# Second block: another order of heads in the channels, fewer key transfers, x1 in two buffers, and turns elsewhere in the order

### Which function is being tuned?

```python
def attention(xw, w_qkv, b_qkv, w_proj, b_proj):
    qkv = jnp.einsum('bhwc,cd->bhwd', xw, w_qkv) + b_qkv
    qkv = qkv.reshape(Bw, N, 3, HEADS, HEAD_DIM)
    q, k, v = (qkv[:, :, 0], qkv[:, :, 1], qkv[:, :, 2])
    q = q * (1.0 / jnp.sqrt(jnp.float32(HEAD_DIM)))
    attn = jnp.einsum('bnhd,bmhd->bhnm', q, k)
    attn = jax.nn.softmax(attn, axis=-1)
    out = jnp.einsum('bhnm,bmhd->bnhd', attn, v).reshape(Bw, h, w, DIM_OUT)
    return jnp.einsum('bhwc,cd->bhwd', out, w_proj) + b_proj
...
xn = layernorm(x, g1, b1)
windows, Hp, Wp = window_partition(xn, WS)
attn_out = window_unpartition(attention(windows, w_qkv, b_qkv, w_proj, b_proj), WS, Hp, Wp, H, W)
x = shortcut + attn_out
h = layernorm(x, g2, b2)
h = jax.nn.gelu(jnp.einsum('bhwc,cd->bhwd', h, w_fc1) + b_fc1, approximate=False)
h = jnp.einsum('bhwc,cd->bhwd', h, w_fc2) + b_fc2
return x + h
```

### What was edited?

Query and key channels are laid out by turns: within a band of 32, even rows hold one head and odd rows the other. The weights and biases are laid out so in the set-up (twelve small bias loads in place of one, and more vector steps). A head's keys are then every second row, so that two transfers with a step of two rows take the place of six. `x1` has two buffers, and `residual` waits for the readers of two groups back. TensorE's list turns the first probabilities ahead of the keys and the last ahead of the queries, turns x behind the values, and turns x1 between the two halves of fc2. ScalarE copies x behind the values, and GpSimd adds x1's constant row after two of the four scalings.

```diff
--- before.py
+++ after.py
@@ -1021,7 +1021,7 @@
         total_of = sb('total', [128, 2, 2 * heads])
         inv_total = sb('inv_total', [128, 2, 2 * heads])
         mixedT = sb('mixedT', [DIM + 1, 2, NT])
-        x1 = sb('x1', [TT, PAIRS, DIM])
+        x1 = sb('x1', [TT, 2, PAIRS, DIM])
         x1_res = sb('x1_res', [TT, 4, PAIRS, DIM])
         x1T_high = sb('x1T_high', [DIM, NT], F32R)
         x1T_low = sb('x1T_low', [DIM, NT], F32R)
@@ -1044,6 +1044,7 @@
         setup = ExitStack()
         with setup:
             b_proj = setup.enter_context(nc.sbuf_tensor(f'{cfg.name}_b_proj', [128, DIM], F32))
+            w_turns = setup.enter_context(nc.sbuf_tensor(f'{cfg.name}_w_turns', [DIM, 2 * DIM], F32))
             s_zero = did['setup_zeroed']
             s_par = did['setup_loaded']
             s_vec = did['setup_vector']
@@ -1051,14 +1052,24 @@
             s_act = did['setup_scalar']
             loads = []
 
+            def by_turns(a):
+                return a.rearrange('c (b d j) -> c b d j', b=BANDS, j=J)
+
+            def heads_apart(a):
+                return a.rearrange('c (b j d) -> c b d j', b=BANDS, j=J)
+
             def column(a):
                 return a.rearrange('(c o) -> c o', o=1)
 
             def every_row(a, n):
                 return a.rearrange('(o c) -> o c', o=1).broadcast_to([128, n])
-            loads += [(ident[:, :], const['ident']), (w_fc1[:, :], par['fc1_w']), (w_fc2[:, :, :], par['fc2_w'].rearrange('(c p) n -> p c n', p=128)), (w_qkv[0:DIM, :], par['qkv_w']), (w_proj[0:DIM, :], par['proj_w']), (b_qk[:, :], par['qkv_b'][0:2 * DIM].rearrange('(t c) -> c t', t=2)), (b_v[:, :], column(par['qkv_b'][2 * DIM:3 * DIM])), (b_fc1[:, :], par['fc1_b'].rearrange('(c p) -> p c', p=128)), (row_fc2[:, :], every_row(par['fc2_b'], DIM))]
+            loads += [(ident[:, :], const['ident']), (w_fc1[:, :], par['fc1_w']), (w_fc2[:, :, :], par['fc2_w'].rearrange('(c p) n -> p c n', p=128)), (w_qkv[0:DIM, :], par['qkv_w']), (w_proj[0:DIM, :], par['proj_w']), (b_v[:, :], column(par['qkv_b'][2 * DIM:3 * DIM])), (b_fc1[:, :], par['fc1_b'].rearrange('(c p) -> p c', p=128)), (row_fc2[:, :], every_row(par['fc2_b'], DIM))]
             loads += [(norm_par[:, n:n + 1], column(par[k])) for n, k in enumerate(['g1', 'b1', 'g2', 'b2'])]
             loads += [(b_proj[:, :], every_row(par['proj_b'], DIM))]
+            for band in range(BANDS):
+                for j in range(J):
+                    first = 32 * band + j * D
+                    loads += [(b_qk[32 * band + j:32 * band + 32:J, t:t + 1], column(par['qkv_b'][t * DIM + first:t * DIM + first + D])) for t in range(2)]
             with nc.Block() as block:
 
                 @block.sync
@@ -1094,6 +1105,9 @@
                     def split(high, low, whole):
                         step(nc.vector.tensor_copy(high, whole))
                         step(nc.vector.tensor_tensor(low, whole, high.bitcast(F32), ALU.subtract))
+                    for t in range(2):
+                        side = slice(t * DIM, (t + 1) * DIM)
+                        step(nc.vector.tensor_copy(by_turns(w_turns[:, side]), heads_apart(w_qkv[0:DIM, side])))
                     dve.wait_ge(s_mul, 1)
                     step(nc.vector.tensor_tensor(b_qk[:, :], b_qk[:, :], psT[0:DIM, 0:2], ALU.add))
                     step(nc.vector.tensor_scalar(b_qk[:, 0:1], b_qk[:, 0:1], D ** (-0.5), None, ALU.mult))
@@ -1102,7 +1116,9 @@
                     step(nc.vector.tensor_scalar(w_qkv[0:DIM, :], w_qkv[0:DIM, :], norm_par[:, 0:1], None, ALU.mult))
                     step(nc.vector.tensor_scalar(w_qkv[0:DIM, 0:DIM], w_qkv[0:DIM, 0:DIM], D ** (-0.5), None, ALU.mult))
                     step(nc.vector.tensor_scalar(w_fc1[:, :], w_fc1[:, :], norm_par[:, 2:3], None, ALU.mult))
-                    split(w_qk_high[:, :], w_qk_low[:, :], w_qkv[0:DIM, 0:2 * DIM])
+                    for t in range(2):
+                        side = slice(t * DIM, (t + 1) * DIM)
+                        split(by_turns(w_qk_high[:, side]), by_turns(w_qk_low[:, side]), heads_apart(w_qkv[0:DIM, side]))
                     split(w_fc1_high[:, :], w_fc1_low[:, :], w_fc1[:, :])
                     step(nc.vector.tensor_copy(scr[0:DIM, 0:128], bcast(b_v[:, 0:1], 1, 128)[:, :, 0]))
                     dve.wait_ge(s_mul, 2)
@@ -1112,12 +1128,14 @@
                 def _(pe):
                     pe.wait_ge(s_par, 16 * len(loads))
                     pe.wait_ge(s_zero, 1)
-                    for n in range(3):
-                        nc.tensor.matmul(psT[0:DIM, n:n + 1], w_qkv[0:DIM, n * DIM:(n + 1) * DIM], norm_par[:, 1:2], start=True, stop=True)
+                    pe.wait_ge(s_vec, 2)
+                    for n in range(2):
+                        nc.tensor.matmul(psT[0:DIM, n:n + 1], w_turns[:, n * DIM:(n + 1) * DIM], norm_par[:, 1:2], start=True, stop=True)
+                    nc.tensor.matmul(psT[0:DIM, 2:3], w_qkv[0:DIM, 2 * DIM:3 * DIM], norm_par[:, 1:2], start=True, stop=True)
                     for c in range(CHUNKS):
                         last = nc.tensor.matmul(psT[:, 3 + c:4 + c], w_fc1[:, c * 128:(c + 1) * 128], norm_par[:, 3:4], start=True, stop=True)
                     last.then_inc(s_mul, 1)
-                    pe.wait_ge(s_vec, 12)
+                    pe.wait_ge(s_vec, 16)
                     nc.tensor.matmul(psM[:, 0, 0:DIM], scr[0:DIM, 0:128], w_proj[0:DIM, :], start=True, stop=True).then_inc(s_mul, 1)
 
         def dma_total(parity, upto):
@@ -1127,7 +1145,7 @@
             return 0 if isinstance(g, int) and g < 0 else dma_total(parity, g // 2 + 1)
 
         def spread_total(g):
-            return 0 if isinstance(g, int) and g < 0 else 16 * BANDS * J * (g + 1)
+            return 0 if isinstance(g, int) and g < 0 else 16 * J * (g + 1)
 
         with nc.Block() as block:
             s_load = [did['x_loaded_even'], did['x_loaded_odd']]
@@ -1152,10 +1170,8 @@
                 def spread(n, parity):
                     sp.wait_ge(did['k_hat'], upto(n))
                     sp.wait_ge(did['scored'], upto(n - 2, 1, 2))
-                    for band in range(BANDS):
-                        for j in range(J):
-                            rows = slice(32 * band + j * D, 32 * band + (j + 1) * D)
-                            sp.dma_start(k_heads[rows, parity, j, :], k_hat[rows, :]).then_inc(did['k_spread'], 16)
+                    for j in range(J):
+                        sp.dma_start(k_heads[j:DIM:J, parity, j, :], k_hat[j:DIM:J, :]).then_inc(did['k_spread'], 16)
 
                 def store(n, parity):
                     sp.wait_ge(did['x2'], upto(n))
@@ -1265,13 +1281,14 @@
                             side = slice(c * 128, (c + 1) * 128)
                             product(psM[:, bank, 0:NT], w_fc1_high[:, side], w_fc1_low[:, side], x1T_high[:, :], x1T_low[:, :]).then_inc(did['fc1_made'], 1)
 
-                    def output(d, bank):
+                    def output(d, h, bank):
                         if exists(g + d, groups):
                             pe.wait_ge(did['hid'], upto(g + d, CHUNKS - 1, CHUNKS))
-                            for p in range(PAIRS):
+                            for p in (2 * h, 2 * h + 1):
                                 for c in range(CHUNKS):
                                     last = nc.tensor.matmul(psM[0:TT, bank, p * DIM:(p + 1) * DIM], hid[:, c, p * TT:(p + 1) * TT], w_fc2[:, c, :], start=c == 0, stop=c == CHUNKS - 1)
-                            last.then_inc(did['fc2_made'], 1)
+                            if h == 1:
+                                last.then_inc(did['fc2_made'], 1)
 
                     def turn_x(d):
                         if exists(g + d, groups):
@@ -1292,21 +1309,22 @@
                             last.then_inc(did['x1_turned'], 1)
 
                     scores(0)
+                    turn_probs(-1, 2)
                     free(('hid', -4, 1, CHUNKS), ('x2', -5), ('v_heads', 0), ('k_hat', 0))
                     keys(1, A)
-                    turn_probs(-1, 2)
+                    turn_probs(-1, 3)
                     free(('hid', -4, 2, CHUNKS), ('x1', -3), ('q_hat', 0))
                     queries(1, B)
-                    turn_probs(-1, 3)
-                    turn_x(2)
                     mix(-1)
                     free(('k_hat', 1), ('hid', -4, 1, CHUNKS), ('x2', -5), ('v_heads', 0))
                     values(1, A)
+                    turn_x(2)
                     free(('q_hat', 1), ('hid', -4, 2, CHUNKS), ('x1', -3))
                     project(-2, B)
+                    free(('v_heads', 1), ('k_hat', 1), ('hid', -4, 1, CHUNKS), ('x2', -5))
+                    output(-4, 0, A)
                     turn_x1(-3)
-                    free(('v_heads', 1), ('k_hat', 1), ('hid', -4, 1, CHUNKS), ('x2', -5))
-                    output(-4, A)
+                    output(-4, 1, A)
                     free(('x1', -2), ('q_hat', 1), ('hid', -4, 2, CHUNKS))
```

(20 more changed lines are left out.)

### Where does the old version spend its time?

How to read it: one execution, slowest core, us unless ns; L and a number is a source line. 1 busy time by engine, 2 the same in 40 slices (tenths; PEclk the granted TensorE clock), 3 DMA queues, 4 the chain that set the end, 5 groups by cost and what they waited for, 6 DMA issues and landing times. The chain is left out here.

```text
span 7534.4 us, 313308 instructions
## 1 busy us (share of the span) xinstructions
PE 7125.2 (95%) x110894; PEld 5485.8 (73%) x110894; DVE 6291.5 (84%) x13110; ACT 6293.5 (84%) x11444; POOL 5480.2 (73%) x6349
## 2 busy tenths in 40 slices
PE   7999999999999999999999968999999999998998
PEld 4777777777777777777777757777777777777777
DVE  5888888888888888888888857887887887887886
ACT  5999999999999999999999957777777777777776
POOL 3777777777777777777777756776776776776775
PEclk9999999999999999999999979999999999999999
DMA  0111111111111111111111111111111111111111
GB/s 21 30 29 30 30 30 29 29 30 30 30 29 30 30 30 30 29 30 30 30 29 30 29 24 36 41 42 40 41 41 40 41 41 40 41 41 40 42 41 34
DMA packets 379978, 252.67 MB, mean 34 GB/s; under 512 B 284184, under 2 KB 359704, under 8 KB 378520
## 3 DMA queue, kind: packets, MB, share of 16 engines
q1 hardware_dynamic: 378522, 233.09, 12.6%
HBM read 78.64 MB, written 77.07 MB: 21 GB/s over the span
## 5 line engine op out<-in xcount | busy, mean ns | idle before, releaser
L879 POOL TENSOR_TENSOR swin_score<-swin_score,swin_top 113x588 f32<-113x588 f32 x1024 | 1204.6, 1176 | 741.0 <-DVE swin_top L751 740.3
L1546 POOL TENSOR_TENSOR plain_prob<-plain_prob,plain_inv_total 128x384 f32<-128x384 f32 x784 | 635.0, 831 | 671.6 <-DVE plain_inv_total L1459 671.6
L622 ACT ACTIVATE swin_probT<-swin_ps_probs 128x339 f32<-128x339 f32 x2048 | 924.4, 451 | 196.1 <-PE swin_ps_probs L479 176.1
L479 PE MATMUL swin_ps_probs<-swin_ident,swin_prob 113*128 113x113 f32 x6144 | 991.2, 270 | 7.1 <-ACT swin_probT L622 7.1
L479 PEld LDWEIGHTS swin_ps_probs<-swin_ident,swin_prob 113*128 113x128 f32 x6144 | 667.8, 141 | 355.1 <-issue 321.6
L746 DVE TENSOR_TENSOR swin_score<-swin_ps_scores,swin_bias_tab 113x588 f32<-113x588 f32 x1024 | 777.2, 759 | 173.9 <-PE swin_ps_scores L469 172.6
L751 DVE TENSOR_REDUCE swin_top<-swin_score 113x12 f32<-113x588 f32 x1024 | 769.1, 751 | 0.2
L628 ACT ACTIVATE swin_prob<-swin_score 113x588 f32<-113x588 f32 x1024 | 719.2, 702 | 5.8 <-POOL swin_score L879 2.9
L1344 ACT ACTIVATE plain_hid<-plain_ps_dense,plain_b_fc 128x512 f32<-128x512 f32 x588 | 404.3, 688 | 340.1 <-PE plain_ps_dense L1193 322.1
L782 DVE SCALAR_TENSOR_TENSOR swin_x<-swin_y,swin_y_rstd,swin_x_res 98x96 f32<-98x96 f32 x1024 | 603.1, 646 | 0.8 <-POOL swin_y_rstd L897 0.7
L493 PEld LDWEIGHTS swin_ps_mixed<-swin_probT,swin_v_heads 128*32 128x32 f32 x24576 | 422.5, 109 | 223.2 <-issue 145.8
(11 more groups left out here) (185 smaller groups left out, 21081.0 us busy)
## 6 DMA issues: line engine op xcount, KB each, us to landing
swin_k_heads<-swin_k_hat SPq DMA_DIRECT2D x1024, 36.8 KB
plain_x_in<-between_blocks SPq DMA_DIRECT2D x784, 48.0 KB, 2.2
plain_k_heads<-plain_k_hat SPq DMA_DIRECT2D x1176, 32.0 KB, 2.0
out_dram<-plain_x SPq DMA_DIRECT2D x784, 48.0 KB
swin_x_in<-in_x SPq DMA_DIRECT2D x224, 136.5 KB
between_blocks<-swin_x SPq DMA_DIRECT2D x224, 136.5 KB
swin_x_in<-in_x SPq DMA_DIRECT2D x224, 19.5 KB
between_blocks<-swin_x SPq DMA_DIRECT2D x224, 19.5 KB
```

The costliest lines, as they stand in the source:

```text
L479: last = nc.tensor.transpose(psP[:, n * QT:(n + 1) * QT], prob[0:QT, p, 2 * hp:2 * hp + 2, :].rearrange('p h k -> p (h k)'), ident[0:QT, 0 ...
L622: nc.scalar.activation(to, psP[:, 0:3 * QT], ACT.Copy).then_inc(did['probT'], 1)
L879: nc.gpsimd.tensor_tensor(view, view, bcast(top[0:QT, p % 2, :], 2, WIN), ALU.subtract).then_inc(did['shifted'], 1)
L1546: nc.gpsimd.tensor_tensor(pair, pair, bcast(inv_total[0:QT, p // 2, p % 2 * heads:(p % 2 + 1) * heads], 2, WIN), ALU.mult).then_inc(did['p ...
```

### How long did it take before?

| | |
|---|---|
| time, median of 3 runs | 7529.35 us (7528.52 to 7531.7) |
| the profiled execution's own time | 7536.2 us |
| span of its profile | 7534.4 us |
| mean granted TensorE clock | 0.987 |
| busy: TensorE (PE) | 7125.2 us (95%) |
| busy: VectorE (DVE) | 6291.5 us (84%) |
| busy: ScalarE (ACT) | 6293.5 us (84%) |
| busy: GpSimd (POOL) | 5480.2 us (73%) |

### What happened to the run time?

Faster: a run takes 2.8% less time than it did.

| | before | after |
|---|---|---|
| median time | 7529.84 us (4 runs, 7528.52 to 7531.7) | 7319.27 us (4 runs, 7314.53 to 7324.22) |
| ratio to before, 95% interval | | 0.9720 (0.9703 to 0.9737) |
| span of the profile | 7534.4 us | 7322.4 us |

A forecast was written before the change was run, and what follows sets the result against it. With the x1 loop opened, TensorE was taken as the next limit at 14.4 us a group: 7529 less 155 (196 groups times 0.79 us) plus 8 for set-up gives 7382 us, range 7335 to 7455 us.

The forecast's parts named there:

- The loop over x1: Second block: moments, GpSimd's constant row, then the vector engine's add into the single x1 fill the whole 15.20 us period.
- That the second buffer alone frees 1.1 us of the loop: At the x1 add: the projection it reads ended at 6014.74, so a second x1 buffer alone frees about 1.1 us.
- TensorE's floor, 14.4 us a group: Next limit in the second block: TensorE busy 13.83 us of a group, plus 0.55 us of idle time left.
- the matmul row's 0.75: TensorE's idle wait for the normalised x ahead of its turn, 0.75 us a group, to vanish with x turned behind the values.
- The key transfers: SyncE's key loads per group: two should take about 1.3 us where six took 3.77, landing ahead of the earlier scores.
- The cover of the copies: TensorE's list: queries cover the copy before the mix; fc2's 1.4 us covers two 0.6 us copies, perhaps 0.1 us short.
- The set-up: Before the groups: eleven more small loads and four more vector steps cost about 8 us.

### Why was the prediction right in its direction and too small in its size?

**The main cause.** The kernel before went round in a loop of engines, not at the pace of one of them. Its 15.20 us a group were 8.46 us from the vector engine's moments to the add into the single x1, which waited for GpSimd's last use of it, and 6.74 us from there to the next moments. The change takes that loop away and shortens the ones behind it. With one x1 buffer put back, all else changed, the kernel took 7527.4 us, 1.0003 of before: without the second buffer there is no gain. But with the two buffers alone it took 7469.1 us, a quarter of the gain. Directly behind stood loops that pass through TensorE's list: moments, normalised x, turn, mix, values, projection, fc2, result, moments, 14.86 us; and a second by way of the normalised x1, its turn and the whole of fc2, 14.87 us. Turning x behind the values takes the mix and the values out of the first, and turning x1 between the halves of fc2 gives the second 1.4 us. With x turned early again the changed kernel took 7528.7 us, with x1 turned early again 7469.6 us, with six key transfers again 7415.8 us, and as it is 7319.3 us. These worths don't add up (they come to over 660 us, for a gain of 210), because the longest loop alone sets the period. The new places of the turned probabilities and of GpSimd's constant row were not put back by themselves, so what they are worth is not shown.

**The loop over x1: right.** I named it from the 2.49 us that the vector engine waited ahead of the x1 add, which ended 0.14 us after GpSimd's constant row, and the kernel with all else changed and one buffer, 7527.4 us, shows it as the limit. The profile's chain that ended last is no witness for it. Before, it was GpSimd's work and "issue" time, with the vector engine at 0%, though 6.74 us of each round of the loop are the vector engine's; and with two buffers and x turned early, where another loop of 15.22 us was the limit, it was GpSimd's work and "issue" time again ("issue" 51.3% of the chain in 34 us before, 51.5% in 32 us there).

**That the second buffer alone frees 1.1 us of the loop: right for that loop, not for the kernel.** Alone it brought the period from 15.20 to 14.86 us. I took TensorE's busy row for the next limit and did not follow the other loops. In the sum this did no harm, since the turns' new places opened them too.

**TensorE's floor, 14.4 us a group: the step that failed, a term that was mis-sized.** It was 13.83 us of busy time, taken as fixed work, and 0.55 us of idle time. Measured were 13.32 and 0.78 us, together 14.10 us. The busy row shrank by 0.51 us a group with the same products. It was not the clock: over five groups with a granted clock of 1.00 in both kernels the row was busy for 13.99 us a group before and 13.38 us after (stretch and length, then busy us of PE, PEld, DVE, ACT and POOL, the granted clock, the DMA share and GB/s):

```profile
6007.44:6083.43 75.99, 69.93 (x992) 54.82 (x977) 62.02 (x172) 56.40 (x96) 53.98 (x70) 1.00 0.18 41
```

```profile
6001.36:6071.86 70.50, 66.91 (x982) 54.10 (x976) 62.51 (x172) 56.34 (x96) 54.04 (x70) 1.00 0.18 45
```

The row counts each product to its modelled end, and behind the last one ahead of a stop no next product overlaps that end. The projection shows it, with the same eight products: before, it was busy for 1.13 us from 6013.61, and after 0.12 us of idle time the next product began at 6014.86; now the next product begins 0.87 us after its first (6006.78 to 6007.65). Those are 0.26 us of the difference (1.13 against 0.87); the rest was not taken apart. The weight loads' busy time is a steadier measure: 1147.74 us in 1600 us before, 10.90 us a group at 15.20, and 1143.76 in 1500 us after, 10.75 us at 14.10. The Trainium skill, page Perfetto Trace Analysis, section Identifying the Most-Contended Engine, has it that matmul busy share is a poor measure of how near a kernel is to TensorE's limit, and that the share of weight loads is one of two to take instead. This case's traces agree: the matmul row moved by 3.7% with unchanged work, the loads by 1.4%. Had I used the idle row of the weight loads ahead of the turn of x (95.8 us in 1500 us, 0.97 us a group) for the wait and not the matmul row's 0.75, part of the difference would have been seen.

The whole miss is in this term: 196 groups times the 0.30 us between 14.40 and 14.10 are 59 us, of the 63 us by which the gain was larger than forecast. By the timeline, 196 times the 1.09 us between 15.20 and 14.11, less 6.6 us of set-up, are 207 us of the 210.6 measured.

**The key transfers: right, but worth more than I said.** They took 1.24 us where about 1.3 was forecast. I counted nothing for them. With six transfers the changed kernel took 7415.8 us: the scores waited for the last of them 77 times in 1500 us, 68.7 us in all, and about half of the loss lies in 20 groups in which TensorE's granted clock was lower after such a wait, in one of them 0.50 (1.2 GHz) for some 3 us. With two x1 buffers and the old orders the number of transfers made no difference (7469.1 and 7471.6 us). There too the six came late in half of the groups (35.2 us of waiting in 1500 us), but without that wait TensorE waited longer for the normalised x, in the loop that set the period.

**The cover of the copies: half right.** The queries now stand ahead of the mix, and it waits for no copy. But the third turned set of probabilities is now turned ahead of the keys, and its copy waits for ScalarE's table load (6001.13 to 6002.41), so that the fourth turn is held by 0.46 us in each group:

```profile
6001.13 1.28 ACT L1415 ACT_TABLE_LOAD   x1
...
6002.43 0.49 ACT L1350 ACTIVATE plain_probT<-plain_ps_probs 128x384 f32<-128x384 f32 x1
...
6003.06 0.52 PE L1248 MATMUL plain_ps_probs<-plain_ident,plain_prob 128*128 128x128 f32 x3 [0.46 <-ACT plain_probT L1350]
```

The two copies of x1 were forecast 0.1 us short of cover; TensorE waited 0.18 us for them. Both are now stops in a list that TensorE otherwise works without a break.

**The set-up: right.** From the last step of the first block on the vector engine to the first partial moments of the second it is 35.3 us before (4429.89 to 4465.17) and 41.9 us after (4433.10 to 4474.99): 6.6 us more, where 8 were forecast. The twelve bias loads take 7.57 us of SyncE's queue, where the one load took 0.43 us; what follows the loads is about 0.5 us shorter.

### What carries over to other kernels?

Where every engine is below its limit and one wait comes in every group, look for the loop: start at one instruction, follow what releases what until the same instruction of the next group, and see that the pieces add up to the period. Then do the same for the next loops before sizing a change, as the period falls only to the longest that is left; a part that gains nothing alone can be needed by the others. A chain that names one engine and "issue" time does not name the loop. For TensorE's floor take the spacing of its instructions in a stretch without waits, or the weight loads, and not the matmul row's busy time in a stretch that has stops.

### What did the runs show of the hardware?

The vector engine's subtraction that makes the low part of x (two operands in SBUF, 96x512) took 0.69 us in the first two groups, where GpSimd stood idle, and 1.35 us in 180 of the 196, where the first 0.8 us of it overlap GpSimd's scaling of the probabilities; the subtraction for x1, which reads one operand from PSUM, took 0.62 to 0.69 us throughout. The line for the first, with least, median and greatest duration in ns, in the changed kernel:

```profile
L1517 DVE TENSOR_TENSOR plain_xT_low<-plain_xT,plain_xT_high x196: 686/1350/1354, 4481.7 to 7249.6; 96x512 fp32r<-96x512 f32 x196
```

The longer the overlap, the longer it took: with 0.55 us of overlap 1.09 us (at 4790.43 and at 5304.15), with 0.66 us 1.22 us (at 4945.47), with 0.8 us 1.35 us. In the groups it stands between the result of fc2 and the moments, on every loop that runs through the vector engine's list. The Trainium skill, page GPSIMD Engine Reference, section Specifications, has it that GpSimd's ways into SBUF are shared with the vector engine, with contention for vector instructions that have two operands in SBUF. The traces agree in that the time grows with the overlap, and in that the subtraction with one operand in PSUM overlaps the same scaling and keeps its time; no run took the overlap away, so the cause is argued from these groups.

With x1 turned ahead of fc2, the result of fc2 was added 0.29 us after the modelled end of its last product in one group and 0.65 us after it in the next (6020.64 against 6019.99), whose period was 15.23 us. Six of some 190 groups of that kernel were such. What makes them later stays open.
